# The odd Wk tiles that VectorE turns: own buffer, pairs 1, 3 and 5, turned ahead of the last key's low part

**Profile.** How to read it: one execution, slowest core, us unless ns; L and a number is a source line. 1 busy time by engine, 2 the same in 40 slices (tenths; PEclk the granted TensorE clock), 3 DMA queues, 4 the chain that set the end, 5 groups by cost and what they waited for, 6 DMA issues and landing times.

```text
span 1056.3 us, 19143 instructions
## 1 busy us (share of the span) xinstructions
PE 1029.2 (97%) x6730; PEld 983.4 (93%) x6730; DVE 742.2 (70%) x1863; ACT 562.9 (53%) x884; POOL 171.1 (16%) x357
## 2 busy tenths in 40 slices
PE   6999999998999999999999999999999997999998
PEld 6999999998999999999999999999999996788886
DVE  4888667465847676676767677676767767888886
ACT  4644778546635455464544545454554544555553
POOL 0000000000012322223222222323222234000000
PEclk9999999999999999999999999999999999999999
DMA  8777756789299966754454935447453549999998
GB/s 233 167 160 205 269 182 254 269 317 300 59 254 222 234 144 148 188 118 121 95 143 109 209 97 119 119 100 196 120 146 92 119 160 315 366 365 401 398 422 360
DMA packets 258373, 219.02 MB, mean 207 GB/s; under 512 B 220564, under 2 KB 232884, under 8 KB 244664
## 3 DMA queue, kind: packets, MB, share of 16 engines
q1 hardware_dynamic: 248536, 180.68, 59.8%
q10 hardware_dynamic: 9216, 33.56, 8.1%
q0 software_dynamic: 576, 4.19, 1.0%
HBM read 174.10 MB, written 54.79 MB: 217 GB/s over the span
## 4 chain that ended last, share of the span: by engine, by line
PE 89%; DMA 4%; DVE 3%; ACT 1%; issue 1%; DVEq 1%; SPq 1%; ACTq 0%
PE tk_bank L59 24%; PE tk_bank L61 24%; PE tk_bank L60 24%; PE tk_bank L106 3%; PE tk_bank L1890 3%; PE tk_bank L1892 3%; PE tk_bank L1235 2%; DMA k_rows<-in_Wk_dram 2%; PE tk_bank L1219 1%; PE tk_bank L1220 1%; PE tk_bank L1226 1%; DMA b_weights<-scratch_b 1%; PE tk_bank L1270 1%; PE tk_bank L1271 1%; DVE tk_bank L405 1%
## 5 line engine op out<-in xcount | busy, mean ns | idle before, releaser
L59 PE MATMUL tk_bank<-b_weights,k_turned 128*128 128x384 f32 (+2 forms) x1056 | 347.7, 329 | 2.1 <-DVE b_weights L937 1.4
L60 PE MATMUL tk_bank<-b_weights,k_turned 128*128 128x384 f32 (+2 forms) x1056 | 339.0, 321 | 0.0
L61 PE MATMUL tk_bank<-b_weights,k_turned 128*128 128x384 f32 (+2 forms) x1056 | 338.9, 321 | 0.0
L59 PEld LDWEIGHTS tk_bank<-b_weights,k_turned 128*128 128x128 f32 x1056 | 198.7, 188 | 5.8 <-DVE b_weights L937 1.6
L60 PEld LDWEIGHTS tk_bank<-b_weights,k_turned 128*128 128x128 f32 x1056 | 198.9, 188 | 1.4
L61 PEld LDWEIGHTS tk_bank<-b_weights,k_turned 128*128 128x128 f32 x1056 | 198.4, 188 | 0.0
L1337 ACT ACTIVATE k_turned<-tk_bank 128x512 fp32r<-128x512 f32 x124 | 70.6, 594 | 50.0 <-DVE tk_bank L1553 50.0
L1553 DVE STREAM_TRANSPOSE tk_bank<-k_rows 128x512 f32<-128x512 f32 x128 | 87.6, 708 | 8.6 <-DMA k_rows<-in_x_dram 8.3
L1366 ACT ACTIVATE k_rows<-tk_bank 128x512 f32<-128x512 f32 x31 | 18.6, 599 | 117.6 <-PE tk_bank L1226 117.6
L1561 DVE TENSOR_TENSOR k_turned<-tk_bank,k_turned 128x512 fp32r<-128x512 f32 x124 | 79.8, 685 | 0.9
L59 PE MATMUL tk_bank<-k_turned,a_T 128*128 128x256 f32 x256 | 73.7, 288 | 4.4 <-DVE a_T L383 3.9
(11 more groups left out here) (300 smaller groups left out, 2308.3 us busy)
## 6 DMA issues: line engine op xcount, KB each, us to landing
k_rows<-in_x_dram SPq DMA_DIRECT2D x32, 1024.0 KB, 4.8
k_rows<-in_x_dram SPq DMA_DIRECT2D x128, 256.0 KB, 4.6
late_x<-in_x_dram SPq DMA_DIRECT2D x18, 1024.0 KB, 10.0
out_dram<-late_x ACTq DMA_DIRECT2D x36, 512.0 KB, 14.5
k_rows<-in_Wq_dram SPq DMA_DIRECT2D x16, 1024.0 KB, 4.9
early_x<-in_x_dram SPq DMA_DIRECT2D x14, 1024.0 KB, 8.2
out_dram<-early_x ACTq DMA_DIRECT2D x28, 512.0 KB, 13.2
k_rows<-in_Wk_dram SPq DMA_DIRECT2D x40, 256.0 KB, 4.9
```

Of the source, the lines that this page charges most:

```text
L59: pe.matmul(out, lh, rh, start=start, stop=False, skip_group_check=skip)
L60: pe.matmul(out, lh, rl, start=False, stop=False, skip_group_check=skip)
L61: return pe.matmul(out, ll, rh, start=False, stop=stop, skip_group_check=skip)
```

**Old kernel.**

- median of 3 runs: 1058.85 us (1058.62 to 1060.67)
- the profiled execution's own time: 1058.39 us
- its span in the trace: 1056.3 us
- TensorE (PE) busy: 1029.2 us, 97%
- VectorE (DVE) busy: 742.2 us, 70%
- ScalarE (ACT) busy: 562.9 us, 53%
- granted TensorE clock, mean: 0.995
- Wk loads, DMA issues: 40 of 256 KB, 4.9 us each to landing

**Task.**

```python
def _L0_xattn_ref(text, features, Wq, bq, Wk, bk):
    Q = jnp.einsum('btx,dx->btd', text, Wq) + bq
    K = jnp.einsum('bpx,dx->bpd', features, Wk) + bk      # features (4, 64, 2048), Wk (2048, 2048)
    scores = jnp.einsum('btd,bpd->btp', Q, K) * scale
    attn = jax.nn.softmax(scores, axis=-1)
    return jnp.einsum('btp,bpd->btd', attn, features)
...
    x = x + jnp.tanh(g_xattn[0]) * _L0_xattn_ref(_layernorm(x, axis=-1), ctx_4096, ...)
    x = x + jnp.tanh(g_ffn[0]) * _L0_ffn_ref(_layernorm(x, axis=-1), ...)
```

**Patch.** The odd tiles that VectorE turns now lie in pairs 1, 3 and 5, and are loaded into rows[2] with a semaphore of their own. The first of them is loaded at the start, each later one as soon as VectorE has turned the one before; likewise the odd tiles that TensorE turns follow each other in rows[1]. In VectorE's program the first two turns of such a tile stand ahead of the low part of the last key, where they stood behind it.

```diff
--- before.py
+++ after.py
@@ -33,7 +33,7 @@
 OUT_OF_RANGE = -1.0e30
 PICKED = 1.0e30
 EARLIER = slice(0, TILES - 1)
-ODD_BY_VECTOR = (2, 4, 6)
+ODD_BY_VECTOR = (1, 3, 5)
 
 ALU = mybir.AluOpType
 ACT = mybir.ActivationFunctionType
@@ -129,6 +129,7 @@
     diag_done, mu_ready, bias_turned = m.sem("diag_done"), m.sem("mu_ready"), m.sem("bias_turned")
     gates_ready, bias_kept, ctx_summed = m.sem("gates_ready"), m.sem("bias_kept"), m.sem("ctx_summed")
     rows_in = [m.sem(f"rows_in{u}") for u in range(2)]
+    odd_in = m.sem("odd_in")
     blocks_in = [m.sem("blocks_in"), rows_in[0]]
     turned, hi_done, lo_done = m.sem("turned"), m.sem("hi_done"), m.sem("lo_done")
     block_turned, block_hi, block_lo = m.sem("block_turned"), m.sem("block_hi"), m.sem("block_lo")
@@ -152,12 +153,17 @@
 
     def rows_count(j):
 
-        return sum(16 * QUADS if i in ODD_BY_VECTOR else 16 for i in range(j + 1))
+        return 16 * sum(i not in ODD_BY_VECTOR for i in range(j + 1))
+
+    def odd_after(j):
+
+        same = [i for i in range(j + 1, HALF) if (i in ODD_BY_VECTOR) == (j in ODD_BY_VECTOR)]
+        return same[0] if same else None
 
     def load_odd(sp, j):
 
         if j in ODD_BY_VECTOR:
-            load_quads(sp, rows[1], rows_in[1], 2 * j + 1)
+            load_quads(sp, rows[2], odd_in, 2 * j + 1)
         else:
             load(sp, 2 * j + 1, 1)
 
@@ -185,11 +191,13 @@
                          ("bu2", "bu2")):
             sp.dma_start(keep[dst][:], io[src].broadcast_to([P, 1])).then_inc(small_in, 16)
         load_key_blocks(sp, 0)
+        load_odd(sp, ODD_BY_VECTOR[0])
         sp.wait_ge(turned, C + GROUPS)
         load_key_blocks(sp, 1)
         for j in range(HALF - 1):
             sp.wait_ge(turned, C + GROUPS * (j + 2))
-            load_odd(sp, j + 1)
+            if odd_after(j):
+                load_odd(sp, odd_after(j))
             if j + 2 < HALF - 1:
 
                 sp.wait_ge(block_turned, GROUPS * (j + 1))
@@ -401,16 +409,16 @@
         def odd_turn(j, g):
             dve.drain()
             if g == 0:
-                dve.wait_ge(rows_in[1], rows_count(j))
-            dve.transpose(turned_order(bank[g][:]), block_order(rows[1][:], g)).then_inc(turned, 1)
+                dve.wait_ge(odd_in, 16 * QUADS * (ODD_BY_VECTOR.index(j) + 1))
+            dve.transpose(turned_order(bank[g][:]), block_order(rows[2][:], g)).then_inc(turned, 1)
 
         def body(j, first=False):
-            if not first:
-                low_part(dve, 2 * j - 1, 1)
             odd = j in ODD_BY_VECTOR
             if odd:
                 odd_turn(j, 0)
                 odd_turn(j, 1)
+            if not first:
+                low_part(dve, 2 * j - 1, 1)
             for g in range(GROUPS):
                 rows_lo(j, g)
                 turn(j, g)
```

**After the run.** The kernel needs nearly the same time, 0.3% less.

The changed kernel took 1056.75 us (median of 10 runs, 1054.71 to 1057.61), the kernel before 1059.82 us in the 10 runs beside them (1058.10 to 1061.10). The ratio is 0.997, with a 95% interval of 0.9959 to 0.9981: faster by 0.3%, 3.07 us by the medians.

The account below looks back on a forecast made before the run. VectorE was taken to hold back its pairs in the keys stage. Walking the eight pairs through, pair 6 ends at about 106.5 us in place of 109.2, 2.7 us gained: 1056.2 us, range 1053.5 to 1058.8 us.

Parts of the forecast that it names:

- held back by VectorE: Keys stage, pairs whose odd tile VectorE turns: 12.87 us against 13.04, though TensorE has 1.9 us less to do.
- the turns and the rows: Keys stage: 1.55 us of turns put into VectorE's idle 1.96 us, no DMA wait; 1.7, 2.4 and 1.5 us, some 5.6.
- Pairs 3 and 5: Keys stage, pairs newly given to VectorE: about 11.8 us each, with other VectorE work standing ahead of them.
- The diagonals and the mean: VectorE work ahead of pairs 3 and 5; the mean's copies, 0.6 and 0.9 us, eat idle time the turns should fill.
- Pair 1: Keys stage: VectorE has only 1.38 us idle ahead after a lagging start; 13.0 us, next to nothing won.
- a pair that TensorE turns: Keys stage, pairs whose odd tile TensorE turns itself: 13.04 us each, from durations of before.
- the added load: Start of the kernel: the extra early load of 1 MB was said to fall where SyncE waits anyway.
- the way to the other side: Keys stage: early load delays the first tiles, nearly full VectorE pushes later pairs; 1061.2 us; chance of slower 0.06.
- 1 us at the start and 0.8 us a pair: Keys stage: assumed delays from the early load and from nearly full VectorE, set against the gain, giving 1061.2 us.
- What the stage won: Stages after the keys: said to follow TensorE and shift with it, so the 2.7 us gained stays.

**Why the prediction was right, and where it was off.**

The prediction was 1056.2 us, with faster as the likeliest; measured were 1056.75 us and a gain of 3.07 us (ratio 0.997, 0.9959 to 0.9981), where 2.7 us were forecast. The forecast started from 1058.85 us for the kernel before, which took 1059.82 us beside the changed one. That the two gains lie so close is in part luck: pairs 3 and 5 gave 0.7 us more than forecast, and pair 4 took back 0.5 us that the forecast did not have.

The main cause, shown: in pairs 2, 4 and 6 VectorE used to wait 1.96 us for the last key of the pair before, subtract its low part, and only then do the first two turns of an odd tile, 1.55 us, which all of the pair hung on. Now it does these turns in that wait, and pairs 3 and 5, which took 13.04 and 12.97 us with TensorE turning the tile, take 11.29 and 11.60 us. With that order alone put back, and everything else of the change kept, the kernel took 1060.96 us, no better than the kernel before (ratio 1.0005, 0.9990 to 1.0019). The own buffer is the condition: with the new order and the old shared buffer, the rows came too late to be turned in the wait, VectorE waited 2.77 us for them in pair 2, and the kernel took 1062.97 us, 0.2% more than before. What the own buffer gives with the old order was measured in pairs 1, 3 and 5 alone.

Point by point:

- That a pair turned by VectorE is held back by VectorE, not by TensorE, was right. Such pairs took 12.87, 13.47 and 12.77 us before. With the turns in the wait, the own buffer and the first load out of the way, they took 11.11, 11.75 and 11.10 us, and the trace shows no wait of TensorE for VectorE in them.
- The prediction had it that the turns and the rows would be worth some 5.6 us in pairs 2, 4 and 6, and only part of it in pairs 1, 3 and 5. That was right in kind and near in size: with pairs 2, 4 and 6, and the first load moved behind the load that pair 1 needs, the keys stage was 5.2 us shorter in the trace than before (2.9 us in the changed kernel), and the kernel took 1054.81 us (ratio 0.9962, 0.9948 to 0.9976).
- Pairs 3 and 5 were put at 11.8 us and took 11.29 and 11.60. The diagonals and the mean, 0.6 and 0.9 us on VectorE, were charged with about 0.6 us each; what they cost is only what no longer fits into the wait. In the kernel before the low part started 0.87 us behind the bias (44.99 and 44.12 us). In the changed kernel that would be 58.83 us ahead of pair 3 and 83.62 us ahead of pair 5, and it started at 59.01 and 84.12 us: 0.18 and 0.50 us late, and by 0.18 and 0.49 us the two pairs are longer than the 11.11 us of a pair whose turns fit into the wait.
- Pair 1 was said to give next to nothing, at 13.0 us. Pairs 1 and 2 together took 28.53 us before and 28.38 us after, and 28.63 us with TensorE turning the tiles of both.
- Missed: a pair that TensorE turns was taken at 13.0 us throughout, but pair 4 took 13.50. The two matmuls of the mean, 0.61 us, stand in it. In the kernel before they fell into a pair in which TensorE waited 0.90 and 0.35 us for VectorE anyway; now they lie on TensorE's path, as they do in the 11.75 us above. TensorE in the changed kernel:

```profile
68.99 0.61 PE L293 MATMUL tk_bank<-a_diag,k_ones 128*128 128x128 f32 x4
```

- Wrong, without harm: that the added load falls where SyncE waits anyway. In the kernel before SyncE issued eight block loads from 8.13 us on, until 24.51 us, and waited 0.5 us; with four more it went on until 29.91 us, and the next plain load went out at 29.95 us in place of 25.02 us. This was harmless for a reason the prediction did not name: the tile loaded at the start is the very one that pair 1 needs next, and the load that went out late is for pair 2, which TensorE starts to turn at 46.07 us. With pairs 2, 4 and 6 or with 3 and 5, that load stands ahead of pair 1's own tile, TensorE waited 3.50 and 6.41 us for it, and the kernels took 1061.04 and 1062.98 us. So the way to the other side that the prediction named, an early load that delays the first tiles, is real; the move to pairs 1, 3 and 5 is what avoids it here. The move costs 2.3 us of keys stage in the traces against the best placement tried. The price that the prediction put on that way, 1061.2 us from 1 us at the start and 0.8 us a pair, follows from these terms only if five pairs are meant, which it did not say.
- What the stage won came through to the end: from the last key's bias to the end of the span it was 934.0 us before and 934.4 us after.

**What to carry to other kernels.**

An engine with a fixed program order that waits for a result should have work ahead of that wait whose inputs are already there; look at what stands right behind the wait and whether it really depends on it. Such a move needs its data early, so buffer and order belong together: here the buffer without the order gave nothing (in pairs 1, 3 and 5), and the order without the buffer cost 2 us. An early load isn't free either: ask which load it overtakes, and who waits for that one.

**What the runs showed of the hardware.**

When TensorE, busy until then, waited 3.50 us for a load (pairs 2, 4 and 6, the added load at the start), the granted clock was 0.91 in the window from 34 to 36 us, within the wait, and 0.50 (1.2 GHz) from 36 to 42 us; the wait ended at 36.67 us. Four turns of TensorE took 1.13 us there and 0.65 us at full clock. With 6.41 us of waiting, until 39.19 us (pairs 3 and 5 alone), it was 0.52 from 36 to 38 us and 0.50 from 38 to 42 us. The kernel before, in which TensorE's waits between 22 and 126 us were at most 1.04 us long, had a granted clock of 1.00 all through that stretch. The Trainium skill (TensorE: Matmul & The Clock Gate, What's actually happening) names 1.2 GHz and 2.4 GHz as the two levels between which recent activity decides; the windows agree, as their lowest and highest values are 0.50 and 1.00.

The clock also fell at two later places, which the change does not touch. Windows of the kernel before (in the changed kernel they have 0.93 and 0.84, in the one with the order put back 0.66 and 0.83):

```profile
250.00:260.00 10.00, 9.67 (x67) 9.41 (x66) 6.60 (x13) 4.46 (x8) 0.00 (x0) 0.83 0.92 358
...
890.00:900.00 10.00, 8.19 (x24) 6.13 (x25) 5.61 (x18) 4.20 (x5) 0.00 (x0) 0.66 1.01 424
```

The mean clock of a whole execution differs too, and with it the time: among 35 runs of the kernel before, the 15 with a mean clock of 0.995 or more had a median of 1059.11 us, the 16 with 0.993 or less one of 1060.91 us. That is 1.8 us, more than half of the effect studied here, and a reason to read a change of 0.3% from fixed points in the traces as well as from the times. That the falls at these two places make up the difference was not tested.
